# Head mixture: heads scored in pairs on row halves, head sums on Pool, loop unrolled by two

## The diff under test

A step now handles a query tile of two heads. q and k of a pair are stored densely, and two matmuls on rows 0 to 63 and 64 to 127 write two banks; one maximum and two exponentials follow. The scores have two pairs of banks, the transposed probabilities one pair, copied by one ScalarE operation of 1024 columns. The attention is transposed back in its own bank instead of misc. VectorE makes the products with the expert weights, and Pool sums them over the heads. Pool makes three value tiles of each batch and VectorE the fourth. xnT, v, picked and y have two buffers by the batch's parity (the loop body holds two batches), so the copies of xnT, v and the mask are gone. The misc uses and VectorE's pieces have new places.

```diff
-    USES = {0: {"A": "q1", "B": "k1", "D": "xnT", "E": "v0"}, 1: {"A": "v1", "B": "v2", "C": "v3", "D": "back3"},
...
+    USES = {0: ["v0"], 1: ["v1"], 2: ["v2", "q2"], 3: ["v3", "k2"], 6: ["q3", "y0"], 7: ["k3", "y1"],
+            10: ["q0", "y2"], 11: ["k0", "out"], 14: ["q1", "xnT"], 15: ["k1"]}
...
+    def bodies(emit, eng):
+        emit(0, 0)
+        with eng.Fori(0, (B - 4) // 2) as j:
+            emit(j * 2 + 1, 1)
+            emit(j * 2 + 2, 2)
+        for n in range(B - 3, B):
+            emit(n, n)
...
+            def sum_pair(own, n, p, par, y_turned=None):      # Pool
+                c = n * PAIRS + p
+                pool.wait_ge(back_taken, c + 1)
...
+                    own.only(nc.gpsimd.tensor_tensor(y[:, par, :, 0:VC], y[:, par, :, 0:VC], yprod[:, p % 2, 0], ALU.add))
+                    nc.gpsimd.tensor_tensor(y[:, par, :, 0:VC], y[:, par, :, 0:VC], yprod[:, p % 2, 1],
+                                            ALU.add).then_inc(summed, 1)
...
+            def exps(c, i, par):                              # ScalarE
...
+                for hh in range(2):
+                    last = nc.scalar.activation(prob[:, p % 2, hh, i, :], PS[:, 2 * (i % 2) + hh, :], ACT.Exp,
+                                                bias=nmax[:, p % 2, i, hh:hh + 1], accum_out=den[:, p, i, hh:hh + 1])
...
+            def take_turned(c, p, j):
...
+                nc.scalar.activation(probT[:, p % 2, j], PS[:, TURN:TURN + 2, :], ACT.Copy).then_inc(turned_taken, 1)
...
+            def body(n, k):
+                at = so_far(n_uses, len(START), n, k)
+                for s in range(STEPS):
+                    p, i = divmod(s, T)
+                    c = n * PAIRS + p
+                    take_turned(c, p, i)
+                    if p + 1 < PAIRS or k + 1 < B:
+                        exps(c + 1, i, (p + 1) % PAIRS)
+                    for name in uses_at(s, k):
+                        run_use(name, batch_of(name, n), at, batch_of(name, k) % 2)
+                        at = at + 1
+                    if i == 1 and (p or k >= 1):
+                        take_att(c - 1)
...
-                nc.tensor.matmul(PS[:, i, :], q[:, pr % 2, i * P:(i + 1) * P], kz[:, pr % 2, h % 2, :],
-                                 start=True, stop=True).then_inc(in_scores, 1)
+                for hh in range(2):                           # PE, scores
+                    rows = slice(hh * DH, (hh + 1) * DH)
+                    last = nc.tensor.matmul(PS[:, 2 * (i % 2) + hh, :], q[rows, p % 2, i * P:(i + 1) * P],
+                                            kt[rows, p % 2, :], start=True, stop=True)
...
+                    pe.wait_ge(turned_taken, c * T + j)       # PE, turn
...
+            def run_use(name, b, at, par):                    # PE
+                if not (isinstance(at, int) and at == 0):
+                    pe.wait_ge(misc_taken, at)
...
+                for s in range(STEPS):                        # PE, body: scores, turn, half product, uses, back
...
+                    turn(c, p, i)
+                    if i < 2:
+                        js = (0, 1) if i == 0 else (2, 3)
+                        if p:
+                            half_product(n, c - 1, p - 1, par, js)
...
+                    for name in uses_at(s, k):
+                        run_use(name, batch_of(name, n), at, batch_of(name, k) % 2)
+                        at = at + 1
+                    if i == 2 and (p or k >= 1):
+                        back(c - 1)
...
+                nc.vector.tensor_reduce(nmax[:, p % 2, i, :], PS[:, 2 * (i % 2):2 * (i % 2) + 2, :], AX.X, ALU.max,
```

More of the change, by code:

```diff
@@ L545, in phase_head_mixture @@
     PAIRS = H // 2
+    STEPS = PAIRS * T
     VC = E * DH
     GC = H * E
+    W = VC + 2 * GC
     SCALE = float(DH) ** -0.5
     CH = 3
[L550 to L559, removed]
@@ L583, in batch_of @@
[L583 to L601, removed]
@@ new lines, in phase_head_mixture, with active, batch_of, uses_at @@
+    OF_NEXT = {"v0", "v1", "v2", "v3", "q0", "k0", "q1", "k1"}
+    OF_BEFORE = {"y0", "y1", "y2", "out"}
+    def active(name, k):
+        if name == "xnT":
+            return k + 2 < B
+        return k + 1 < B if name in OF_NEXT else k >= 1 if name in OF_BEFORE else True
+    def batch_of(name, n):
+        return n + 2 if name == "xnT" else n + 1 if name in OF_NEXT else n - 1 if name in OF_BEFORE else n
+    def uses_at(s, k):
+        return [name for name in USES.get(s, []) if active(name, k)]
@@ new lines, in n_uses, with so_far, misc_at @@
+    def n_uses(k):
+        return sum(len(uses_at(s, k)) for s in range(STEPS))
+    def so_far(per_body, start, n, k):
+        if isinstance(n, int):
+            return start + sum(per_body(m) for m in range(n))
+        return (n - 1) * per_body(1) + start + per_body(0)
+    def misc_at(name, n, k):
+        order = [u for s in range(STEPS) for u in uses_at(s, k)]
+        return so_far(n_uses, len(START), n, k) + order.index(name)
+    def bodies(emit, eng):
[5 more added lines that the diff above has]
+            emit(n, n)
@@ new lines, in value_tile @@
+            def value_tile(own, b, par, i, done):
+                own.only(nc.gpsimd.tensor_tensor(
+                    vprod[:, :, :, :],
+                    xvg[:, i, 0:VC].rearrange("p (a e k) -> p a e k", a=1, e=E).to_broadcast([P, H, E, DH]),
+                    wv[:, i, :].rearrange("p (h e a) -> p h e a", h=H, a=1).to_broadcast([P, H, E, DH]),
+                    ALU.mult))
+                own.ran(nc.gpsimd.tensor_tensor(vprod[:, :, 0, :], vprod[:, :, 0, :], vprod[:, :, 1, :], ALU.add))
+                own.ran(nc.gpsimd.tensor_tensor(vprod[:, :, 2, :], vprod[:, :, 2, :], vprod[:, :, 3, :], ALU.add))
+                own.sync()
+                own.only(nc.gpsimd.tensor_tensor(vprod[:, :, 0, :], vprod[:, :, 0, :], vprod[:, :, 2, :], ALU.add))
+                if i == 0 and not (isinstance(b, int) and b < 2):
+                    pool.wait_ge(in_att, (b - 1) * PAIRS)
+                nc.gpsimd.tensor_tensor(v[:, par, i], vprod[:, :, 0, :], vprod[:, :, 4, :], ALU.add).then_inc(v_by_pool, 1)
+                pool.wait_ge(v_by_pool, done)
@@ L708, in _ @@
             pool.wait_ge(gates_ready, 1)
[L709 to L719, removed]
+            value_tile(own, 0, 0, 0, 1)
@@ L721, in _ @@
+            value_tile(own, 0, 0, 1, 2)
+            bodies(body, pool)
+            own = Chain(pool, pool_steps, so_far(own_steps, 8, B, B))
+            sum_pair(own, B - 1, 3, (B - 1) % 2)
         @block.scalar
         def _(act):
[L723 to L732, removed]
-                nc.scalar.activation(prob[:, h % 2, i, :], PS[:, i, :], ACT.Exp, bias=nmax[:, h % 2, i:i + 1],
-                                     accum_out=den[:, h, i:i + 1]).then_inc(exp_done, 1)
@@ new lines, in take_turned, with take_att @@
+            def take_turned(c, p, j):
+                act.wait_ge(in_turned, c * T + j + 1)
+                if j == 0 and not (isinstance(c, int) and c < 2):
+                    act.wait_ge(in_att, c - 1)
+                nc.scalar.activation(probT[:, p % 2, j], PS[:, TURN:TURN + 2, :], ACT.Copy).then_inc(turned_taken, 1)
+            def take_att(c):
+                act.wait_ge(in_att, c + 1)
+                nc.scalar.activation(attT[:, :], PS[:, ATT, :], ACT.Copy).then_inc(attT_ready, 1)
@@ L765, in run_use @@
                 elif name[0] == "q":
-                    pr = int(name[1])
-                    take(k)
-                    if not (isinstance(b, int) and b == 0 and pr < 2):
-                        act.wait_ge(in_scores, (b * PAIRS + pr - 1) * 2 * T)
-                    nc.scalar.activation(q[:, pr % 2, :], misc, ACT.Copy, scale=SCALE).then_inc(misc_taken, 1)
+                    p = int(name[1])
+                    if not (isinstance(b, int) and b == 0 and p < 2):
+                        act.wait_ge(in_scores, (b * PAIRS + p - 1) * T)
@@ L822, in _ @@
+            for at, name in enumerate(START):
+                run_use(name, int(at == SECOND_XNT), at, int(at == SECOND_XNT))
+            for i in range(T):
+                exps(0, i, 0)
+            bodies(body, act)
+            take_att(B * PAIRS - 1)
+            for e, name in enumerate(END):
+                run_use(name, B - 1, so_far(n_uses, len(START), B, B) + e, 0)
         @block.tensor
         def _(pe):
-            def scores(b, h, i, k_use=None):
-                if not (isinstance(b, int) and b == 0 and h == 0):
-                    pe.wait_ge(exp_done, (b * H + h - 1) * T + i + 1)
-                if i == 0 and h % 2 == 0:
-                    pe.wait_ge(misc_taken, k_use + 1)
-                pr = h // 2
-                nc.tensor.matmul(PS[:, i, :], q[:, pr % 2, i * P:(i + 1) * P], kz[:, pr % 2, h % 2, :],
-                                 start=True, stop=True).then_inc(in_scores, 1)
@@ L835, in turn @@
-            def turn(b, h, j):
-                if j == 0:
```

(188 more changed lines are left out.)

398 lines of the change are left out of this document (128 added, 270 removed).

## The computation

```python
wv = _topk_mask(x @ Ws, 2) * sigmoid(x @ Ws)          # per token, head, expert
xv = einsum('btd,edk->btek', x, Wv)
v = einsum('bthe,btek->bhtk', wv, xv)
probs = softmax((q * dh ** -0.5) @ k.T)               # 512 x 512 for each head
attn = einsum('bhij,bhjd->bihd', probs, v)
mask_o = _topk_mask(x @ Wd, 2)
out = einsum('bthe,bthk,ekd->btd', mask_o, attn, Wo)
```

## Baseline

| what | value |
|---|---|
| median of 3 runs | 2740.03 us (2736.09 to 2742.01) |
| span of the profiled execution | 2730.7 us |
| PE, VectorE (DVE), ScalarE (ACT), Pool busy | 86%, 74%, 56%, 51% |
| PE busy, 936 to 1103 us | 152.7 of 167 us, granted clock 0.98 |
| VectorE, ScalarE, Pool busy there | 127.1, 108.0, 90.1 us |

### One profiled run, no edit

The page is one execution under the profiler, slowest core; times in us unless marked ns, Lnnn a source line. Parts: engine busy times, 40 slices in busy tenths (PEclk is TensorE's granted clock), DMA queues, the critical chain, the costliest instruction groups (busy, mean ns, idle before and its releaser), DMA issues. The chain is left out here.

```text
span 2730.7 us, 44861 instructions
## 1 busy us (share of the span) xinstructions
PE 2344.4 (86%) x13121; PEld 1257.7 (46%) x13121; DVE 2011.4 (74%) x4181; ACT 1520.4 (56%) x3107; POOL 1384.5 (51%) x1251
## 2 busy tenths in 40 slices
PE   5778786789999999998999999984999999999947
PEld 3444453344444444444544444442455555555433
DVE  5788876687777877777777778757878777877473
ACT  3444442566666666666666666650666566666621
POOL 7899994546654456644466544502434333434420
PEclk8998887899999999999999999996999999999968
DMA  2000000000000000000000000001111111111062
GB/s 73 1 0 0 0 0 14 1 1 0 0 0 0 0 0 0 0 0 0 0 0 0 0 0 0 0 0 56 49 52 51 43 54 40 56 42 58 4 232 78
DMA packets 69201, 61.80 MB, mean 23 GB/s; under 512 B 10304, under 2 KB 60608, under 8 KB 69088
## 3 DMA queue, kind: packets, MB, share of 16 engines
q1 hardware_dynamic: 67936, 59.43, 7.0%
q10 hardware_dynamic: 1152, 0.79, 0.2%
HBM read 42.62 MB, written 17.56 MB: 22 GB/s over the span
## 5 line engine op out<-in xcount | busy, mean ns | idle before, releaser
L936 DVE TENSOR_REDUCE b_nmax<-banks 128x1 f32<-128x512 f32 x512 | 346.7, 687 | 274.7 <-PE banks L832 259.8
L832 PE MATMUL banks<-b_kz,b_q 128*128 128x512 f32 x1024 | 539.0, 609 | 1.3 <-ACT b_kz L776 1.3
L691 POOL TENSOR_TENSOR b_vprod<-b_xvg,b_wv 128x2560 f32<-128x2560 f32 x62 | 296.1, 4776 | 403.3 <-DVE b_wv L970 399.7
L1605 DVE TENSOR_REDUCE c_nmax<-banks 128x1 f32<-128x512 f32 (+3 forms) x1024 | 426.7, 479 | 92.9 <-PE banks L1493 90.9
L733 ACT ACTIVATE b_prob<-banks,b_nmax 128x512 f32<-128x512 f32 x512 | 351.6, 687 | 210.0 <-DVE b_nmax L936 208.1
L841 PEld LDWEIGHTS banks<-ident,b_prob 128*128 128x128 f32 x2048 | 252.5, 141 | 334.5 <-issue 284.4
L741 ACT ACTIVATE b_probT<-banks 128x512 f32<-128x512 f32 x512 | 304.6, 595 | 171.5 <-PE banks L841 165.9
L841 PE MATMUL banks<-ident,b_prob 128*128 128x128 f32 x2048 | 310.6, 274 | 49.6 <-ACT b_prob L733 49.2
L1364 POOL TENSOR_SCALAR_AFFINE_SELECT c_ex<-c_ex 128x384 f32<-128x384 f32 x256 | 133.2, 520 | 340.0 <-ACT c_ex L1413 339.6
L1491 PE MATMUL banks<-c_k,c_qx 128*128 128x512 bf16 (+3 forms) x1024 | 236.7, 307 | 39.3 <-issue 16.3
L1411 ACT ACTIVATE c_ex<-banks 128x512 f32<-128x512 f32 x256 | 152.9, 597 | 202.1 <-PE banks L1514 199.3
(11 more groups left out here) (236 smaller groups left out, 4132.0 us busy)
## 6 DMA issues: line engine op xcount, KB each, us to landing
d_w<-in_L_ffn_w SPq DMA_DIRECT2D x16, 1024.0 KB, 14.6
c_stack<-c_parts SPq DMA_DIRECT2D x192, 64.0 KB, 2.0
c_k<-c_stack SPq DMA_DIRECT2D x64, 96.0 KB
c_qx<-c_stack SPq DMA_DIRECT2D x128, 48.0 KB
c_k<-c_stack SPq DMA_DIRECT2D x128, 48.0 KB
x<-in_L_attn_x SPq DMA_DIRECT2D x16, 256.0 KB, 2.7
out<-x SPq DMA_DIRECT2D x16, 256.0 KB, 3.3
c_qx<-c_shifts SPq DMA_DIRECT2D x128, 6.0 KB
```

The lines of the kernel that those rows point to most:

```text
L691: own.only(nc.gpsimd.tensor_tensor(vprod[:, :, :, :], xvg[:, i, 0:VC].rearrange("p (a e k) -> p a e k", a=1, e=E).to_broadcast([P, H, E, DH]),
L832: nc.tensor.matmul(PS[:, i, :], q[:, pr % 2, i * P:(i + 1) * P], kz[:, pr % 2, h % 2, :], start=True, stop=True).then_inc(in_scores, 1)
L936: nc.vector.tensor_reduce(nmax[:, h % 2, i:i + 1], PS[:, i, :], AX.X, ALU.max, negate=True).then_inc(max_ready, 1)
L1605: nc.vector.tensor_reduce(nmax[:, hf, i, hh:hh + 1], PS[:, bank, c0:c0 + (i + 1) * P], AX.X, ALU.max, negate=True).then_inc(max_done, 1)
```

## Forecast, written ahead of the run

PE's gain was to return as waits for ScalarE: 54 us for eight steps, 29 for the others, some 3 for VectorE and PE gaps; 86 against 84 a batch, times 16 batches +35 us: 2775 us, range 2680 to 2880.

## On the chip

Slower: a run takes 8.2% more time than it did.

The kernel takes 2962.07 us (2959.95 to 2965.84, four runs) against 2741.02 us for the kernel before in the same session: 1.082 times as long, 95% interval 1.0796 to 1.0843. The change costs about 221 us.

What follows compares the result with a forecast made beforehand.

Steps and rivals of the forecast that it cites:

- The overlap of the two scores: On PE, two heads' scores on row halves overlap, so sixteen of 32 scores vanish: 13.7 us a batch, 220 in all.
- the serial stretch: On ScalarE, turned copy and both exponentials precede misc's copy: 5.7 us before the second use or next score needing k.
- the eight steps that wait for misc: Third and fourth step of each pair, with one or two misc uses: about 54 us a batch together.
- the other eight: The remaining steps of a batch, PE-bound at 3.5 us, and two v projections: 29 us together.
- the term of 3 us: Per batch, some 3 us more for VectorE beside a busier Pool and for PE's issue gaps, only estimated.
- the sums over the heads, moved to Pool: VectorE's long sums go to Pool, which has room; claimed to be off the path, with no time of their own.
- The steps bound by PE: The eight steps of a batch outside the serial stretch, put at 3.5 us each.
- The ways to the other side: Waits stay about 13 us a batch and 13.7 come out whole: near 2520 us; or scores don't overlap: near 2980.

## Looking back

### Why the prediction had the side right and the size wrong

The forecast was 2775 us, slower by 35; the kernel took 2962, slower by 221. A batch has 16 steps, each a query tile of two heads; it took 84.0 us before and 99.3 after.

**The main cause, which the forecast named.** What the row halves save on PE is given back as waits on misc, the single PSUM bank of the projections, the transposes of y and the output, which ScalarE empties only behind a copy of 1024 columns and two exponentials. PE's idle time grew from 7.2 to 21.5 us a batch, and all its waits after the change end with such a copy out of misc. The forecast had PE start its next work 5.7 us into a step of this kind, of which a batch has eight; the trace shows one with 5.2 us, PE idle for 2.16 of them. With only the first of a step's misc copies moved ahead of the exponentials the kernel took 2769.5 us: 192.5 of the 221 us were gone.

**The overlap of the two scores.** It was assumed from the value product on column halves, and is there: the four matmul records of two scores fit in 1.13 us, where the two of one took 1.02 before. But the saving was put at 0.86 us a step, and it is 0.66: with the same scores on all 128 rows the pair took 1.72 us from start to start against 1.06, and the kernel 3076 us. The Trainium skill, page "TensorEngine Tiling (Array Packing)", section "Key Properties", says that a change of tiling mode drains the engine. The 0.2 us agree with it, though no run isolates a drain.

**The step that failed: the terms of the sum for a batch other than the serial stretch itself.** The sum had 54 us for the eight steps that wait for misc, 29 for the other eight, and 3 for VectorE beside a busier Pool and for PE's gaps, 86 together. By the distances between score starts the eight steps took 62.6 us and the other eight 37.2. Of the first eight, six took 6.8 us on average, as the forecast had it (54 over 8); 8 us of excess are in the remaining two, the eleventh and twelfth step with 21.6 us. Three terms were too small or missing:

- VectorE beside Pool, the term of 3 us, which was a guess over two effects. In the eleventh step VectorE's maximum starts over 3 us late: an operation on 40 columns that elsewhere takes 0.20 us lasted 3.07 beside a Pool product of 4.48 us, a new value product of 2.81 us came behind it, and then the maximum, two exponentials and a misc copy. With VectorE's value tile cut to one head of eight these two steps fell from 21.6 to 15.5 us and the kernel gained 55 us. The forecast also called the sums over the heads, moved to Pool, off the path because Pool has room in total. With their columns cut to a fifth the kernel gained 93 to 100 us, so they are on it; the way from them to the time is open in part, since 5.1 of the 6.4 us that a batch gained in the trace are PE's busy time at a higher clock (0.92 instead of 0.87). The Trainium skill, "SBUF — State Buffer", section "Who interferes with whom", says that a VectorE instruction with two inputs in SBUF contends with a GpSimd (Pool) instruction that reads SBUF. The weights of 40 columns agree: they have two such inputs, and end 0.06 us behind Pool's product.
- The clock, which had no term. Every price in the sum was one at full speed. The trace grants 0.50, that is 1.2 GHz, for about 3.5 us after PE was busy for only 1.8 us in 4, and a score pair then takes 2.08 us; the mean over the stage is 0.87 against 0.98 before. With throwaway products in the waits the clock went to 0.97, the other eight steps fell from 37.2 to 33.3 us, and the kernel took 2884.9 us, so at least 77 us are the clock's. The Trainium skill, "TensorE: Matmul & The Clock Gate", section "What's actually happening", tells of two levels, 1.2 and 2.4 GHz, and none between. The 0.50 and 1.00 of the windows agree; the values between are windows with both.
- The steps bound by PE. They were put at 3.5 us and take 3.95 at full clock: 1.06 for the scores, 1.02 for the transposes and 1.87 for the value product, from start to start. 0.2 of the excess is the score pair (1.06 against 0.86); the rest lies in the transposes and the value product, and what causes it wasn't tested.

The gains overlap, since shorter waits also keep the clock up: 192.5, 77, 55 and 93 to 100 us are not to be added. Only the reordering and the cut value tile were run together: 2697.8 us, 264 less where the parts sum to 248, and 1.2% under the kernel before.

**The ways to the other side.** That the 13.7 us a batch which two overlapping scores were to save would come out whole (2520 us) needed waits as short as before; PE's idle time tripled. The forecast took these waits before as 13 us a batch, the profile shows PE idle for 7.2. For scores without overlap it gave a time near 2980 us (its own terms, 86 and 13.7 us a batch, give 2995). That the measured one is close to this is luck: the scores do overlap, and without overlap the kernel took 3076 us.

### What to carry to other kernels

When a change takes work off the busiest engine, list for each step what that engine must wait for next and what stands before it in the other engine's queue; a small copy that frees a single bank belongs ahead of long work that nobody needs yet. Work behind long waits may run at half clock: price it at both levels, and let the range hold both. And an engine with room in its total can still hold up a neighbour: look for short operations whose mean has grown, and for a longer one on the neighbour that ends when they end.

### What the runs showed of the hardware

- Two fp32 products of 512 columns on row halves took 1.06 us from start to start, one behind the other on all rows 1.72 us.
- After PE was busy for 1.8 us in 4 (1012 to 1016 us after the change), it worked at 1.2 GHz for about 3.5 us; after another wait of 2.16 us it stayed at full clock for at least 4 us. Adding useless matmuls in the waits made the kernel 77 us faster.
- VectorE's operation on 4 columns took a mean of 945 ns after the change, where it ran beside Pool's 2.9 us sums, and 170 ns where no Pool operation ran beside it (sums cut). Its maximum, which reads PSUM, kept its 1224 ns in both.
- VectorE's weights of 40 columns took 200 ns alone and up to 4336 ns beside Pool's 4.48 us product, and ended 0.06 us behind it.
